# Attention with row maxima taken nine steps ahead instead of six, and both accumulators copied by VectorE

### Which function is being tuned?

```python
xf = x.reshape(B, C, H * W)
theta = jnp.einsum('kc,bcn->bkn', w_theta, xf)
phi = jnp.einsum('kc,bcn->bkn', w_phi, xf)
g = jnp.einsum('kc,bcn->bkn', w_g, xf)
attn = jax.nn.softmax(jnp.einsum('bkn,bkm->bnm', theta, phi), axis=-1)
y = jnp.einsum('bnm,bkm->bkn', attn, g)
out = jnp.einsum('ck,bkn->bcn', w_last, y).reshape(B, C, H, W)
return out + x
```

### Which lines change?

The lead of the maximum products over the steps goes from 6 to 9, and the row's transposes from step 28 to 25 on PE; ACT copies the row in step 28 instead of 29. DVE copies both accumulators, `psYH` ahead of step 0's maximum and `psYL` behind it; ACT copies neither. On PE the first `PH` product of a block moves from step 0 to step 1, and the first `PL` product from step 1 to step 2. The semaphore that counts maxima goes up by 3 each instead of 1.

```diff
-ROW_STEP = 28
-LEAD = 6
+ROW_STEP, ROW_COPY = 25, 28
+LEAD = 9
...
 # PE, one()
-                    if T >= 1:
+                    if is_first(j) and i >= 1 or i == 0 and T >= 1 or i >= 3:
+                        low(b, T - 1)
+                    elif i == 2:
+                        low(b, T - 2)
                         low(b, T - 1)
...
+                    if i == 0 and not is_first(j):
+                        continue
                     pe.wait_ge(ph_done, g * MC + (i + 1))
-                    if i == 0 and not is_first(j):
+                    if i == 1 and not is_first(j):
                         pe.wait_ge(yH_saved, g)
+                        high(T - 1)
...
-                    pe.matmul(psYH[:, :], gA[:, i, 1:2 * CB + 1], PH[:, T % NPH, :], start=i == 0, stop=i == MC - 1).then_inc(pvH_done, 1)
+                    high(T)
...
 # ACT, one()
-                    if i == ROW_STEP + 1 and not is_last(j):
+                    if i == ROW_COPY and not is_last(j):
                         row(g + 1, columns(j + 1))
...
-                    if i == 0 and not is_first(j):
-                        save_high(g - 1, j - 1)
-                if is_last(j):
-                    save_high(g, j)
...
 # DVE
+            def save_high(b, j):
+                v.wait_ge(pvH_done, b * (NB * MC) + (j + 1) * MC)
+                if not is_first(j):
+                    v.wait_ge(z_ready, b * (2 * NB) + 2 * j)
+                v.tensor_copy(YH[:, :], psYH[:, :]).then_inc(yH_saved, 1)
...
                     if i == 0 and not is_first(j):
-                        save_low(b, j - 1)
+                        save_high(b, j - 1)
                     to, s = ahead(T + LEAD - 1)
                     if to < NB:
                         maximum(b, to, s)
                         if s == MC - 1:
                             maxima(b, j + 1)
+                    if i == 0 and not is_first(j):
+                        save_low(b, j - 1)
...
                 if is_last(j):
+                    save_high(b, j)
                     save_low(b, j)
```

More of the change, by code:

```diff
@@ L392, in maxpass @@
                 if s >= 2 or not is_first(j):
-                    pe.wait_ge(a_used, g * MC + (s - 1))
+                    pe.wait_ge(a_used, g * (3 * MC) + 3 * (s - 1))
                 k, t = divmod(s, 4)
@@ L438, in low, with high @@
                 pe.matmul(psYL[0:CB + 1, :], gA[:, i, 0:CB + 1], PL[:, T % NPL, :], start=i == 0, stop=i == MC - 1).then_inc(pvL_done, 1)
+            def high(T):
+                i = T % MC
+                pe.matmul(psYH[:, :], gA[:, i, 1:2 * CB + 1], PH[:, T % NPH, :], start=i == 0, stop=i == MC - 1).then_inc(pvH_done, 1)
             def one(b, j, par):
@@ L881, in padded1 @@
                 act.activation(PH1[:, DIL + 8 * k:DIL + 8 * k + 8, DIL:DIL + W], Xi[:, 8 * k:8 * k + 8, :], ACT.Copy).then_inc(p1H_done, 1)
[L883 to L887, removed]
             def one(b, j, par):
@@ L1136, in maximum @@
                 v.wait_ge(a_ready, b * (2 * NB * MC) + (2 * (j * MC + s + 1) + START))
-                v.reduce_max(mx8[:, j % 2, t, k:k + 1], psA[s % 2][:, :], AX.X).then_inc(a_used, 1)
+                v.reduce_max(mx8[:, j % 2, t, k:k + 1], psA[s % 2][:, :], AX.X).then_inc(a_used, 3)
             def maxima(b, j):
-                v.wait_ge(a_used, b * (NB * MC) + (j + 1) * MC)
+                v.wait_ge(a_used, b * (3 * NB * MC) + 3 * (j + 1) * MC)
                 v.reduce_max(psZ[:, 0:4], mx8[:, j % 2, :, :], AX.X)
```

### Where does the old version spend its time?

How to read it: one execution, slowest core, us unless ns; L and a number is a source line. 1 busy time by engine, 2 the same in 40 slices (tenths; PEclk the granted TensorE clock), 3 DMA queues, 4 the chain that set the end, 5 groups by cost and what they waited for, 6 DMA issues and landing times.

```text
span 6047.1 us, 126248 instructions
## 1 busy us (share of the span) xinstructions
PE 5763.1 (95%) x37248; PEld 4525.3 (75%) x37248; DVE 4292.9 (71%) x8278; ACT 3746.8 (62%) x7187; POOL 3034.7 (50%) x3196
## 2 busy tenths in 40 slices
PE   7999999999999999999999999999999999999999
PEld 5778967788677886778867788677886778867787
DVE  7963689646896468964699546995459954699555
ACT  5874468644686447864378643786437864378643
POOL 5870358702587025861268612686126861268611
PEclk9999999999999999999999999999999999999999
DMA  0000000000000000000000000000000000000000
GB/s 29 1 1 1 1 29 1 1 1 1 29 1 1 1 4 26 1 1 1 11 19 1 1 1 11 19 1 1 1 13 17 1 1 1 15 15 1 1 1 14
DMA packets 22936, 42.42 MB, mean 7 GB/s; under 512 B 4005, under 2 KB 5743, under 8 KB 22383
## 3 DMA queue, kind: packets, MB, share of 16 engines
q1 hardware_dynamic: 22382, 35.76, 1.8%
HBM read 18.98 MB, written 16.78 MB: 6 GB/s over the span
## 4 chain that ended last, share of the span: by engine, by line
PE 86%; ACT 5%; DVE 4%; issue 4%; SPq 0%; DMA 0%; DVEq 0%; POOL 0%; POOLq 0%; ACTq 0%
PE bank L395 8%; PE bank L408 8%; PE bank L409 7%; PE bank L468 7%; PE bank L605 7%; PE bank L438 7%; PE bank L492 4%; PE bank L697 4%; PE bank L728 4%; PE bank L677 2%; PE bank L687 2%; PE bank L679 1%; PE bank L512 1%; PE bank L567 1%; PE bank L504 1%
## 5 line engine op out<-in xcount | busy, mean ns | idle before, releaser
L1175 DVE TENSOR_TENSOR PL<-bank,PH 128x512 fp32r<-128x512 f32 x2048 | 1391.8, 682 | 99.1 <-ACT PH L904 97.3
L1137 DVE TENSOR_REDUCE mx<-bank 128x1 f32<-128x512 f32 x2048 | 1384.6, 682 | 78.8 <-PE bank L395 75.8
L904 ACT ACTIVATE PH<-bank 128x512 fp32r<-128x512 f32 x2048 | 1225.5, 598 | 134.9 <-ACT bank L894 16.8
L894 ACT ACTIVATE bank<-bank 128x512 f32<-128x512 f32 x2048 | 1205.2, 588 | 152.8 <-PE bank L409 149.3
L1497 POOL TENSOR_TENSOR sumA<-sumA,PH 128x512 f32<-128x512 f32 x896 | 1174.9, 1311 | 118.9 <-ACT PH L904 110.3
L1497 POOL TENSOR_TENSOR sumB<-sumB,PH 128x512 f32<-128x512 f32 x768 | 996.9, 1298 | 30.2 <-ACT PH L904 30.0
L395 PE MATMUL bank<-PhS,ThH 128*128 128x512 f32 x2048 | 833.2, 415 | 47.1 <-DVE mx L1137 36.2
L408 PE MATMUL bank<-ThH,PhS 128*128 128x512 f32 x2048 | 836.3, 408 | 37.9 <-DVE PL L1175 35.6
L468 PE MATMUL bank<-PH,gA 128*128 128x512 f32 x2048 | 816.3, 399 | 1.2 <-ACT YH L887 1.1
L438 PE MATMUL bank<-PL,gA 128*65 128x512 f32 x2048 | 812.9, 397 | 1.8 <-DVE PL L1175 1.4
L409 PE MATMUL bank<-ThL,PhA 66*128 66x512 f32 x2048 | 813.4, 397 | 0.0
(11 more groups left out here) (248 smaller groups left out, 11458.2 us busy)
## 6 DMA issues: line engine op xcount, KB each, us to landing
X_sb<-x SPq DMA_DIRECT2D x64, 256.0 KB, 3.0
out<-oo SPq DMA_DIRECT2D x64, 256.0 KB, 2.4
w<-w SPq DMA_DIRECT2D x1, 576.0 KB
w<-w SPq DMA_DIRECT2D x1, 288.0 KB
wkv<-wkv SPq DMA_DIRECT2D x1, 128.0 KB
dnm_sb<-dnm SPq DMA_DIRECT2D x1, 69.0 KB
wlastH_sb<-wlastH SPq DMA_DIRECT2D x1, 65.0 KB
ident_sb<-ident SPq DMA_DIRECT2D x1, 64.0 KB
```

Source lines behind the costliest of these rows:

```text
L894: act.activation(psS[T % NS][:, :], psS[T % NS][:, :], ACT.Exp).then_inc(exp_done, 1)
L904: act.activation(PH[:, T % NPH, :], psS[T % NS][:, :], ACT.Copy).then_inc(ph_done, 1)
L1137: v.reduce_max(mx8[:, j % 2, t, k:k + 1], psA[s % 2][:, :], AX.X).then_inc(a_used, 1)
L1175: v.tensor_tensor(PL[:, T % NPL, :], psS[T % NS][:, :], PH[:, T % NPH, :].bitcast(f32), ALU.subtract).then_inc(pl_done, 1)
```

### How fast was the old version?

| | us |
|---|---|
| median of 3 runs | 6052.17 |
| lowest, highest | 6046.68, 6058.71 |
| profiled execution, its time | 6048.88 |
| its span | 6047.1 |
| PE busy | 5763.1 (95%) |
| DVE busy | 4292.9 (71%) |
| ACT busy | 3746.8 (62%) |
| POOL busy | 3034.7 (50%) |

### Did it help?

Run time went up by 0.72%.

The changed kernel takes 6096.62 us (median of 4 runs, 6090.58 to 6100.87) where the kernel before takes 6052.01. The ratio is 1.0072, with a 95% interval of 1.006 to 1.0084: 44.6 us slower, outside the predicted range.

What follows compares the result with a forecast made beforehand. The prediction took TensorE's queue of 512-column products as the bound, VectorE close behind. It summed 6052 + 14 (block starts) + 15 (prologues) - 5 (last block) = 6076, shaded to 6072 us, between 6034 and 6092.

Steps and rivals of the forecast that it cites:

- The bound: Attention blocks: TensorE's queue of 512-column products bounds, VectorE close behind; a schedule cannot win more than about 85 us.
- The block's start, 14 us: At each of 56 block boundaries, the second copy on VectorE makes step 2's scores 0.25 us later: 14 us.
- The prologue, 15 us: Eight prologues: the larger lead puts three more maxima, 0.61 us each, before the first subtraction: 15 us more.
- The last block, 5 us back: The last block has no maxima and goes by ScalarE; one copy less, 8 x 0.6, gives 5 us back.
- Block 6: What the three earlier maxima leave in block 6 is worth little, as ScalarE's two passes bound those steps.
- The shading from 6076 to 6072: Whole kernel: the terms summed to 6076 us, and the forecast was lowered to 6072 us.
- The way to the other side: Block boundaries: postponed products cover the whole 0.5 us hole, near 6034 us; faster by over 0.2% had chance 0.24.

### Why the direction of the prediction was right and its size too small

**What happened.** The change costs 44.6 us (47.0 between the profiled executions) because it puts more work on VectorE at the two places where TensorE already waits for VectorE: about 26 us where each batch's attention starts (block 0 goes from 40.22 to 43.44 us), about 27 us in the blocks 1 to 6 (0.5 us each, 0.8 in block 2), less 4 us in block 7 and 2 us outside the blocks. With the lead alone the kernel took 6071.3 us, 18.6 more than before; with the changed copies alone 6062.2, 9.5 more; with those copies but `psYH` left to ScalarE 6052.6 against 6050.4, no difference. Counting the row maxima in steps of 3, which makes VectorE wait in an instruction of its own, cost nothing (6052.6 against 6052.7). The prediction had both places and the direction; what failed are the sizes of its two costs, 14 us for the blocks' starts and 15 for the prologues.

**The bound: held.** The prediction put TensorE first and VectorE close behind, with at most 85 us to win. Afterwards TensorE's idle time is 74.0 us ahead of the maximum products and 48.4 ahead of the scores, up by 37 us, and the part that VectorE ended is up by 39.

**The block's start, 14 us: this term was mis-sized, and measured 27.** The prediction walked VectorE's operations at 0.6 us each and had step 2's scores start near 159.95, or 3.36 us after the last product of the old block at 156.59. The trace shows 3.46 us in the mean, against 3.10 before. That walk was right to 0.1 us. It then allowed only 0.25 us for each of 56 boundaries, as the earlier end of ScalarE's wait for the row was to give back what the moved products still cost. It gave nothing: by step 5 the scores start 7.28 us after that product instead of 6.74, 0.54 us later, and blocks 1 to 6 are 0.5 us longer each. Of the 0.54 us, 0.34 are the second copy (7.15 us with the changed copies alone, 6.81 when `psYH` is left to ScalarE), 0.07 the postponed products and the later `psYL` copy, and 0.13 come from the earlier row, which the prediction had counted as a gain: three steps earlier, it leaves VectorE's first subtraction 0.34 us behind TensorE at the block's start instead of 0.21. With the whole change but the row's transposes and copy at steps 28 and 29 again, the scores of step 5 came after 7.15 us. With the lead alone VectorE is as far behind as in the whole change, and the blocks take the same as before; the lag costs only where a second copy follows. In the whole change blocks 1 to 6 cost 27 us, where the changed copies alone cost 18.7 and the lead alone 0.4. The earlier row makes 6 of the other 8, and block 2 the rest: it is 0.28 us longer than its neighbours. VectorE's subtraction of step 11 comes 0.3 us later there, and TensorE pays for it between steps 13 and 24; why only in that block is open.

**The prologue, 15 us: also mis-sized, and measured 26.** Three more maxima were taken at 0.61 us, the distance of two that have their data ready. There every second one waits for the exchange of the two banks: they come 0.80 and 0.61 us apart in turn, three more are 2.2 us, and block 0 is 2.1 to 2.2 us longer where the clock holds, about 17 us over the batches. In 5 of 8 batches the thin stretch (11 products in 5 us) was followed by 3.4 us at 1.2 GHz just as the block's first steps began, 1.6 us more each, 8 us together. The prediction had no such term. With one idle product more behind each of the seven maximum products of the prologue the clock stayed at 2.4 GHz at this place in all batches, block 0 fell to 42.69 us and the kernel from 6096.6 to 6074.7. Of the 17.5 us between the two profiled executions only 6 lie in block 0; 12 lie in stages that the edit does not touch, and why is open. The Trainium skill, "TensorE: Matmul & The Clock Gate", in "Part 1: The HAM clock gate", describes a clock of 2.4 GHz that drops to 1.2 GHz after the array has been too little used; the trace agrees, with a granted clock of 0.66 over 821 to 826 us behind a stretch in which TensorE was busy 3.65 of 5 us.

**The last block, 5 us back: held.** Block 7 has no maxima, and it gave back 3.9 us: 6.7 with the changed copies alone, nothing once `psYH` was left to ScalarE, so it is ScalarE's copy that was saved. The lead alone made block 7 2.4 us longer, for which the prediction had no term; why is open. Block 6 did not change with the lead alone (42.18 us against 42.17), as predicted.

**The shading from 6076 to 6072: the wrong way.** The unreduced terms were already low.

**The way to the other side: it did not happen.** It needed the postponed products to cover the hole. With them postponed and only one copy on VectorE, step 2's scores do come about 0.1 us earlier than before (2.98 us after the last product instead of 3.10, in the mean), but step 5's come 0.07 later (6.81 instead of 6.74), and the blocks take 42.8 us, 0.05 more than before. What TensorE postpones it must still do.

### What carries over to other kernels?

An engine's idle time over the whole span does not say whether it has room at a seam: count its operations between the seam and the first wait of the bound engine before you move one more there. A pause of the bound engine (here 1.03 us of transposes) can hide a hold-up of another (here VectorE's three short operations that finish the maxima). With the whole change but the transposes left three steps behind those operations the kernel took 6131.1 us against 6050.4, and blocks 1 to 5 were 0.5 us longer each than with both moved; so move them together. A prologue made longer by a slow exchange between two engines can cost its own length and then a clock fall behind it.

### What did the runs show of the hardware?

- VectorE's 128x512 operations from PSUM show 0.68 us each but start 0.60 us apart when their data is there. In "VectorE: DVE Perf Modes", section "The TRN2 errata", the Trainium skill gives 120 cycles plus one per element at 0.96 GHz for such a PSUM operation, an estimate of 0.66 us; the recorded 0.68 us agrees roughly, and what counts in the sum is the measured 0.60.
- Where TensorE and VectorE exchange two banks, the maxima of the prologue came 0.61 and 0.80 us apart in turn, 0.70 in the mean, with both engines waiting in between (TensorE 0.34 us at a time).
- The clock fell to 1.2 GHz for 3.4 us behind a stretch in which TensorE was busy 3.65 of 5 us, in 5 of 8 batches; in the other three it held though their maxima came at the same distances. With one idle product behind each maximum product, 4.52 of 5 us, it held in all eight, and in the kernel before, with 4.13 of 5 us, too.
- About 2000 more semaphore instructions on VectorE and some 1700 more register instructions on TensorE, in a kernel with both engines almost full, moved the time by 0.01% (95% interval from 0.09% less to 0.11% more).
